# DeepFM on one core: the last tile's last three pairs as groups of one, and its closing code in smaller pieces

### What does this kernel compute?

```python
v_cat_rows = v_cat[fid, x_cat]                 # 26 fields, 64 numbers each, batch 1024
lin = bias + x_num @ w_num + lin_cat[fid, x_cat].sum(axis=1)
v = concatenate([x_num[:, :, None] * v_num, v_cat_rows], axis=1)
interactions = 0.5 * (v.sum(1)**2 - (v * v).sum(1)).sum(axis=1, keepdims=True)
deep_in = concatenate([x_num, v_cat_rows.reshape(1024, 26 * 64)], axis=1)
h = relu(deep_in @ W1 + b1)                    # 1024 wide
h = relu(h @ W2 + b2)                          # 512 wide
h = relu(h @ W3 + b3)                          # 256 wide
y = lin + interactions + h @ Wo + bo
```

### What was edited?

The last tile has eight groups: five of two pairs, then pairs 10, 11 and 12 alone. The semaphores of its gathers and the loops of GpSimd and ScalarE are changed to suit: the last two tiles stand outside the loops. The copy of the first half of h1, its turn and its split are done in two pieces of 256 columns. Layer 2 of the last tile has its own order, and its second half of the output is added up in another bank. VectorE adds b2 to both halves of h2 before it takes the low parts. The diff, cut to its core:

```diff
+LAST_BLOCKS = BLOCKS[:GROUPS - 2] + [[k] for k in range(2 * (GROUPS - 2), KB)]
+LAST_GROUPS = len(LAST_BLOCKS)
+SPLIT_GROUP = GROUPS - 2
...
-            def gather(t, p):
+            def gather(t, p, last=False):
                 pool.wait_ge(rows_ready, t + 1)
                 pool.sem_inc(gather_open, 1)
                 for f in range(FIELDS):
+                    g, n = divmod(f, 4)
                     pool.indirect_dma_start(
                         emb[p][:, f * ROW:(f + 1) * ROW], None, table,
                         bass.IndirectOffsetOnAxis(ap=rows[p][:, f:f + 1], axis=0),
-                    ).then_inc(gathered[p][f // 4], GATHERED)
+                    ).then_inc(gathered_alone[n // 2] if last and g == SPLIT_GROUP else gathered[p][g], GATHERED)
             gather(0, 0)
             pool.wait_ge(wnum_ready, 1)
             gather(1, 1)
-            with pool.Fori(0, (TILES - 2) // 2) as i:
+            def gather_over(t, p, last=False):
+                pool.wait_ge(x_turned, group_no(t - 1, 0))
+                pool.wait_ge(sum_done, t - 1)
+                pool.wait_ge(sq_done, t - 1)
+                gather(t, p, last)
+            with pool.Fori(0, (TILES - 4) // 2) as i:
                 for p in range(2):
-                    pool.wait_ge(x_turned, group_no(2 * i + p + 1, 0))
-                    pool.wait_ge(sum_done, 2 * i + p + 1)
-                    pool.wait_ge(sq_done, 2 * i + p + 1)
-                    gather(2 * i + p + 2, p)
+                    gather_over(2 * i + p + 2, p)
+            gather_over(TILES - 2, 0)
+            gather_over(TILES - 1, 1, last=True)
...
-            def turn_x(t, p, g, use):
-                pe.wait_ge(gathered[p][g], 2 * len(BLOCKS[g]) * GATHERED * use)
-                for n, k in enumerate(BLOCKS[g]):
+            def turn_x(t, p, g, use, last=False):
+                if last and g in (SPLIT_GROUP, SPLIT_GROUP + 1):
+                    pe.wait_ge(gathered_alone[g - SPLIT_GROUP], 2 * GATHERED)
+                elif last and g == LAST_GROUPS - 1:
+                    pe.wait_ge(gathered[p][GROUPS - 1], 2 * GATHERED * use)
+                else:
+                    pe.wait_ge(gathered[p][g], 2 * len(BLOCKS[g]) * GATHERED * use)
+                for n, k in enumerate(blocks(last)[g]):
...
-            def layer1_end(t, p, use, first, between=None):
-                g = GROUPS - 1
-                hi_products(t, p, g - 1, 0, first)
-                lo_products(t, p, g - 1, 0)
-                turn_x(t, p, g, use)
-                hi_products(t, p, g - 1, 1, first)
-                hi_products(t, p, g, 0, first)
-                lo_products(t, p, g, 0)
-                lo_products(t, p, g - 1, 1)
-                hi_products(t, p, g, 1, first)
-                if between:
-                    between()
-                lo_products(t, p, g, 1)
+            def layer1_end(t, p, use, first, last=False):
+                g = len(blocks(last)) - 1
+                hi_products(t, p, g - 1, 0, first, last)
+                lo_products(t, p, g - 1, 0, last)
+                turn_x(t, p, g, use, last)
+                hi_products(t, p, g - 1, 1, first, last)
+                if last:
+                    lo_products(t, p, g - 1, 1, last)
+                hi_products(t, p, g, 0, first, last)
+                lo_products(t, p, g, 0, last)
+                if not last:
+                    lo_products(t, p, g - 1, 1)
+                hi_products(t, p, g, 1, first, last)
+                lo_products(t, p, g, 1, last)
...
+            def tail_turn_h1(c0, c1, bank, done):
+                for n in range((c1 - c0) // P):
+                    mm = pe.transpose(bank[:, n * P:(n + 1) * P], h1[:, c0 + n * P:c0 + (n + 1) * P], ident[:, :])
+                mm.then_inc(done, 1)
+            def tail_hi(k, c0, bank):
+                half, n = divmod(k, BANK // P)
+                for w in (w2_hi, w2_lo):
+                    pe.matmul(bank[:, 0:H2 // 2], hT_hi[half][:, n * P:(n + 1) * P], w[:, k, c0:c0 + H2 // 2],
+                              start=(k == 0 and w is w2_hi), stop=False)
+            def tail_lo(k, c0, bank):
+                half, n = divmod(k, BANK // P)
+                return pe.matmul(bank[:, 0:H2 // 2], hT_lo[half][:, n * P:(n + 1) * P], w2_hi[:, k, c0:c0 + H2 // 2],
+                                 start=False, stop=(k == H1 // P - 1))
+            def tail_turn_h2(c0, bank, done):
+                for n in range(H2 // 2 // P):
+                    mm = pe.transpose(bank[:, n * P:(n + 1) * P], h2[:, c0 + n * P:c0 + (n + 1) * P], ident[:, :])
+                mm.then_inc(done, 1)
+            def tail_l3_hi(ks, hi):
                 for n, k in enumerate(ks):
                     for w in (w3_hi, w3_lo):
                         pe.matmul(Z[:, 0:H3], hi[:, n * P:(n + 1) * P], w[:, k, :], start=False, stop=False)
-                if between:
-                    between()
-                pe.wait_ge(h_lo_ready, split)
+            def tail_l3_lo(ks, lo):
                 for n, k in enumerate(ks):
                     mm = pe.matmul(Z[:, 0:H3], lo[:, n * P:(n + 1) * P], w3_hi[:, k, :], start=False,
                                    stop=(k == H2 // P - 1))
-                if ks[-1] == H2 // P - 1:
-                    mm.then_inc(l3_done, 1)
+                return mm
...
-                layer1_end(t, p, use, first, between=(lambda: turn_h1(t, 0, hT)) if last else None)
+                            layer3(3 * t)
+                    layer1(t, p, g, use, first, last)
+                if last:
+                    layer1(t, p, GROUPS - 2, use, first, last)
+                layer1_end(t, p, use, first, last)
...
-            ka, kb = range(0, H1 // P // 2), range(H1 // P // 2, H1 // P)
-            bank_a, bank_b = acc[1 - p][0], acc[p][0]
-            layer2(t, ka, bank_a, 0, H2 // 2, between=lambda: turn_h1(t, 1, xT[0]))
+            half_k, quarter = H1 // P // 2, H2 // 2
+            bank_a, bank_b = acc[1 - p][0], acc[1 - p][1]
+            pe.wait_ge(tail_h1_taken[0], 1)
+            tail_turn_h1(0, BANK // 2, hT, tail_turned[0])
+            pe.wait_ge(tail_h1_taken[1], 1)
+            tail_turn_h1(BANK // 2, BANK, xT[1], tail_turned[1])
             pe.wait_ge(z_free, t + 1)
             fm_numeric(p)
-            layer2(t, ka, bank_b, H2 // 2, H2)
-            layer2(t, kb, bank_a, 0, H2 // 2)
-            layer2(t, kb, bank_b, H2 // 2, H2, between=lambda: turn_h2(t + 1, xT[1], 0, H2 // 2))
+            pe.wait_ge(tail_hi_ready[0], 1)
+            for k in (0, 1):
+                tail_hi(k, 0, bank_a)
+            pe.wait_ge(tail_hi_ready[1], 1)
+            for k in (2, 3):
+                tail_hi(k, 0, bank_a)
+            pe.wait_ge(tail_h1_taken[2], 1)
+            tail_turn_h1(BANK, H1, xT[0], tail_turned[2])
+            for k in range(half_k):
+                tail_hi(k, quarter, bank_b)
+            pe.wait_ge(tail_lo_ready[0], 1)
+            pe.wait_ge(tail_lo_ready[1], 1)
+            for k in range(half_k):
+                tail_lo(k, 0, bank_a)
+            pe.wait_ge(tail_hi_ready[2], 1)
+            for k in range(half_k, H1 // P):
+                tail_hi(k, 0, bank_a)
+            for k in range(half_k):
+                tail_lo(k, quarter, bank_b)
+            pe.wait_ge(tail_lo_ready[2], 1)
+            for k in range(half_k, H1 // P):
+                mm = tail_lo(k, 0, bank_a)
+            mm.then_inc(l2_done, 1)
+            for k in range(half_k, H1 // P):
+                tail_hi(k, quarter, bank_b)
+            pe.wait_ge(tail_h2_ready[0], 1)
+            tail_turn_h2(0, xT[1], tail_turned[3])
+            for k in range(half_k, H1 // P):
+                mm = tail_lo(k, quarter, bank_b)
+            mm.then_inc(l2_done, 1)
             pe.wait_ge(total_ready, t + 1)
             layer3_bias(p)
-            layer3(3 * (t + 1), [0, 1], x_hi[0], x_lo[0], between=lambda: turn_h2(t + 2, hT, H2 // 2, H2))
-            layer3(3 * (t + 1) + 1, [2, 3], x_hi[1], x_lo[1])
+            pe.wait_ge(tail_hi_ready[3], 1)
+            tail_l3_hi([0, 1], x_hi[0])
+            pe.wait_ge(tail_h2_ready[1], 1)
+            tail_turn_h2(quarter, hT, tail_turned[4])
+            pe.wait_ge(tail_lo_ready[3], 1)
+            tail_l3_lo([0, 1], x_lo[0])
+            pe.wait_ge(tail_hi_ready[4], 1)
+            tail_l3_hi([2, 3], x_hi[1])
+            pe.wait_ge(tail_lo_ready[4], 1)
+            tail_l3_lo([2, 3], x_lo[1]).then_inc(l3_done, 1)
...
-            with act.Fori(0, (TILES - 2) // 2) as i:
+            with act.Fori(0, (TILES - 4) // 2) as i:
                 for p in range(2):
                     tile(2 * i + 2 + p, p)
+            tile(TILES - 2, 0)
             t, p = TILES - 1, (TILES - 1) % 2
-            take_h1(t, p)
-            h_part(3 * t + 1, hT[:, :], hT_hi[0][:, :])
-            h_part(3 * t + 2, xT[0][:, :], hT_hi[1][:, :])
+            tile(t, p, last=True)
+            def tail_hi(turned, bank, hi, done):
```

(156 more changed lines are left out.)

### Where does the old version spend its time?

The page is one execution under the profiler, slowest core; times in us unless marked ns, Lnnn a source line. Parts: engine busy times, 40 slices in busy tenths (PEclk is TensorE's granted clock), DMA queues, the critical chain, the costliest instruction groups (busy, mean ns, idle before and its releaser), DMA issues.

```text
span 289.3 us, 3386 instructions
## 1 busy us (share of the span) xinstructions
PE 244.4 (84%) x1168; PEld 194.1 (67%) x1168; DVE 119.5 (41%) x242; ACT 72.4 (25%) x125; POOL 203.8 (70%) x215
## 2 busy tenths in 40 slices
PE   0069778989699979989799979989799979979796
PEld 0047546868588858858588858868588858858585
DVE  2737645437431524226231525226231525127443
ACT  3436444413030402113030402113030412013041
POOL 4877777777777777777777777777777777777200
PEclk9997799999799999999799999999799999999999
DMA  6878888363233432333234332433333332333100
GB/s 212 265 206 219 240 240 231 21 108 28 25 35 26 30 26 34 27 27 27 26 34 27 26 27 32 28 26 27 26 27 27 26 27 28 28 28 27 17 2 1
DMA packets 11881, 18.38 MB, mean 64 GB/s; under 512 B 4096, under 2 KB 5504, under 8 KB 11872
## 3 DMA queue, kind: packets, MB, share of 16 engines
q0 software_dynamic: 6656, 6.94, 28.7%
q1 hardware_dynamic: 5216, 11.33, 12.0%
HBM read 18.25 MB, written 0.00 MB: 63 GB/s over the span
## 4 chain that ended last, share of the span: by engine, by line
POOL 47%; PE 21%; issue 16%; DMA 9%; DVE 4%; ACT 1%; POOLq 1%; ACTq 0%
POOL emb L254 47%; DMA emb<-in_table,rows 8%; PE acc L294 8%; PE acc L302 4%; DVE pair_sum L608 3%; PE xT L276 2%; PE Z L355 1%; PE Z L356 1%; PE Z L363 1%; PE acc L355 1%; DMA cat<-in_x_cat 1%; PE acc L356 1%; DVE x_lo L589 1%; ACT x_hi L468 1%; PE xT L342 1%
## 5 line engine op out<-in xcount | busy, mean ns | idle before, releaser
L254 POOL DMA_INDIRECT emb<-in_table,rows x208 | 202.8, 975 | 65.7 <-issue 61.9
L294 PE MATMUL acc<-w_hi,x_hi 128*128 128x512 f32 x208 | 90.4, 435 | 0.0
L294 PE MATMUL acc<-w_lo,x_hi 128*128 128x512 f32 x208 | 85.4, 410 | 0.0
L302 PE MATMUL acc<-w_hi,x_lo 128*128 128x512 f32 x208 | 67.2, 405 | 0.0
L589 DVE TENSOR_TENSOR x_lo<-xT,x_hi 128x256 fp32r<-128x256 f32 (+1 forms) x56 | 22.6, 404 | 103.1 <-ACT x_hi L468 102.9
L468 ACT ACTIVATE x_hi<-xT 128x256 fp32r<-128x256 f32 (+1 forms) x56 | 20.7, 369 | 166.2 <-PE xT L276 166.2
L276 PE MATMUL xT<-ident,emb 128*128 128x128 f32 x104 | 22.6, 293 | 41.6 <-DMA emb<-in_table,rows 40.9
L276 PEld LDWEIGHTS xT<-ident,emb 128*128 128x128 f32 x104 | 12.1, 142 | 55.5 <-DMA emb<-in_table,rows 39.3
L294 PEld LDWEIGHTS acc<-w_hi,x_hi 128*128 128x128 f32 x208 | 41.6, 200 | 8.6 <-ACT x_hi L468 1.2
L302 PEld LDWEIGHTS acc<-w_hi,x_lo 128*128 128x128 f32 x208 | 40.9, 197 | 9.4
L294 PEld LDWEIGHTS acc<-w_lo,x_hi 128*128 128x128 f32 x208 | 41.7, 200 | 6.8
(11 more groups left out here) (79 smaller groups left out, 178.5 us busy)
## 6 DMA issues: line engine op xcount, KB each, us to landing
raw<-in_W SPq DMA_DIRECT2D x18, 512.0 KB, 5.0
emb<-in_table,rows POOLq DMA_INDIRECT x208, 3.3
emb<-in_w_num SPq DMA_DIRECT2D x1, 504.8 KB, 4.1
raw<-in_v_num SPq DMA_DIRECT2D x1, 416.0 KB, 3.5
xnum<-in_x_num SPq DMA_DIRECT2D x8, 48.0 KB, 2.8
vectors_all<-in_vectors SPq DMA_DIRECT2D x1, 384.0 KB, 4.9
cat<-in_x_cat SPq DMA_DIRECT2D x1, 104.0 KB, 2.1
raw<-in_x_num_rows SPq DMA_DIRECT2D x1, 52.0 KB, 3.9
```

Source lines behind the costliest of these rows:

```text
L254: pool.indirect_dma_start(emb[p][:, f * ROW:(f + 1) * ROW], None, table, bass.IndirectOffsetOnAxis(ap=rows[p][:, f:f + 1], axis=0),).then_ ...
L294: pe.matmul(acc[p][h][:, :], x_hi[slot(p, g)][:, n * P:(n + 1) * P], w[:, k, h * BANK:(h + 1) * BANK], start=False, stop=False)
L302: mm = pe.matmul(acc[p][h][:, :], x_lo[slot(p, g)][:, n * P:(n + 1) * P], w1_hi[:, k, h * BANK:(h + 1) * BANK], start=False, stop=last and ...
```

### How long did it take before?

| What | Value |
|---|---|
| time, median of 3 | 294.15 us |
| span of the profiled execution | 289.3 us |
| busy: PE, POOL, DVE, ACT | 244.4, 203.8, 119.5, 72.4 us |
| chain that ended last: POOL, PE, issue, DMA | 47%, 21%, 16%, 9% |
| L254 gathers, 208 of them | 202.8 us busy, 975 ns mean |
| longest gather instruction on POOL from 20 to 50 us | 1.32 us |
| PE busy, 266 to 272 us, 272 to 278, 278 to 284, 284 to 290 | 4.38, 5.46, 6.00, 2.47 us |
| granted TensorE clock in these four | 1.00 |

### Faster or slower?

The kernel now needs 0.59% less time.

The changed kernel takes 291.80 us (median of 20 runs, 288.86 to 293.05) against 293.52 us for the kernel before (median of 20 runs, 290.36 to 294.76). The ratio is 0.9941, with a 95% interval from 0.9912 to 0.9969: the kernel is 0.6% faster, 1.7 us.

A forecast was written before the change was run, and what follows sets the result against it. GpSimd's unchanged gather stream was taken to bound the kernel until the last rows land. Gains of 1.35 (layer 2 sooner), 0.1 (its products) and 0.3 us (h2's end) sum to 1.75, giving 292.4 us, range 291.3 to 293.8.

The forecast's parts named there:

- the stream of gathers: GpSimd's gathers, one every 1.25 us, each landing 3.33 us after its start; claimed unchanged and to bound the gain.
- pairs 10 and 11 would be turned without a wait: TensorE, last tile: pair 10 turned before 268.7, its products and group 4's fill the 1.62 us wait; pair 11 follows.
- nine products would remain after pair 12 landed: TensorE, end of layer 1: 0.25 + 9 x 0.23 = 2.3 us after landing, both halves done by 275.1.
- layer 2 would start 1.35 us sooner: Last tile: with h1 copied and turned in halves, layer 2 starts near 276.0 in place of 277.34, winning 1.35 us.
- the order of the two h2 adds: VectorE, at the end: h2's second half no longer waits for the first half's 0.42 us low part; wins 0.3 us.
- the products of layer 2: TensorE: 48 products of 0.12 us keep it full as before, one small product moved ahead; 0.1 us.
- The strongest way to a slower kernel: GpSimd's last two tiles as straight code: ten gathers 0.38 us longer lose 3.8, giving 296.2 us; slower had chance 0.07.
- The price: GpSimd gathers took up to 1.32 us in straight code; ten at 0.38 us more would lose 3.8 us.
- The sum of 1.75 us: Whole kernel: gain from layer 2's sooner start 1.35, layer 2's products 0.1 and h2's end 0.3; 0.6%.
- The time of 292.4 us: Whole changed kernel: forecast time after a gain of 1.75 us, range 291.3 to 293.8; faster by over 0.5% had chance 0.60.

### Why was the prediction right?

The main cause of the gain is that layer 2 of the last tile starts sooner after GpSimd's last gather: 6.45 us after that gather's start in place of 7.94, 1.49 of the 1.84 us that the traces differ by from there to the end. The table gives the distances from the start of the last gather, in us, each from one trace:

| Kernel | copy of h1's first half starts | layer 2 starts | end |
|---|---|---|---|
| before | 5.84 | 7.94 | 19.9 |
| the groups of one pair alone | 5.10 | 7.19 | 19.23 |
| the rewritten closing code alone | 5.83 | 7.65 | 19.34 |
| whole change, first half of h1 in one piece | 5.11 | 7.10 | 18.77 |
| whole change, VectorE's second add behind the low part | 5.10 | 6.45 | 18.40 |
| whole change | 5.10 | 6.45 | 18.06 |

The groups of one pair end the first half of layer 1 sooner: in every kernel that has them the copy starts 0.73 or 0.74 us earlier. The small pieces shorten what stands between that copy and layer 2, from 7.94 - 5.84 = 2.10 us to 6.45 - 5.10 = 1.35. It takes both. With the groups alone layer 2 starts 0.75 us sooner, with the closing code alone 0.29, and together they win 0.45 more than that sum. The remaining 0.35 us lies after layer 2's start.

Point by point (a pair is two gathered fields of the last tile, and pairs 10, 11 and 12 are its last):

- The prediction said that the stream of gathers is not changed and bounds what can be won. The gathers start 1.25 us apart in both traces' last tile, and the last pair's landing (3.30 us after its gather's start) is now the link of the chain that releases TensorE.
- It said that pairs 10 and 11 would be turned without a wait and that nine products would remain after pair 12 landed, 2.3 us. TensorE waits 0.57 us in front of pair 12, where it had waited 1.62 us in front of pairs 10 and 11, and not in front of those two. From the landing at 276.14 to the start of the turn of h1 at 278.42 there are 2.28 us in the timeline; the chain of waits, which lets an operation begin only when the one before has ended, has the turn at 278.58, after 2.44 us.
- It said that layer 2 would start 1.35 us sooner; it was 1.49 us. This is the term that was sized too small. The copy of the first half started 277.94 - 272.84 = 5.10 us after the last gather's start, where 274.6 - 269.40 = 5.20 was forecast, and the turn and the ReLU of the first piece took 0.24 and 0.39 us, where the turn was put at 0.3.
- It gave 0.3 us for the order of the two h2 adds. With that order alone put back the end came 0.34 us later.
- It gave 0.1 us for the products of layer 2, which was too much. From layer 2's start to the end there are 11.96 us before and 11.61 with the whole change, but 18.40 - 6.45 = 11.95 with the order of the adds put back: 0.01 us is left for the products. TensorE has the same 48 of them in either order.
- The strongest way to a slower kernel was GpSimd's straight code for the last two tiles, priced by a gather instruction of 1.32 us in straight code at the start. With the loops alone changed the ratio was 0.9975 and, again, 1.0012, with 1 inside both intervals, and the last gather to the end took 19.89 and 19.96 us against 19.9. The price was read from 20 to 50 us alone: the trace before has gather instructions of 2.04 us at 7.07 and of 1.85 us at 51.26. But in none of the eight traces does one of more than 1.15 us start later than at 76.92 us, in a loop or in straight code. What the long ones have in common is neither the straight code nor the weights' transfers, the two that the prediction named, but what VectorE does when they start, as told at the end.

The sum of 1.75 us stood against 1.84 in the traces and 1.7 in the times; that it comes so close owes something to luck, as its terms missed by 0.14 and 0.04 one way and by 0.09 the other. The time of 292.4 us was counted from 294.15, the median of three runs; twenty runs of the kernel before gave 293.52, and 291.80 with the change. What the prediction did not see is that its terms don't add up separately: the 1.35 us was worked out for both parts at once, and neither part gives its share of it by itself. With groups of one pair and whole pieces of h1, ScalarE's copy (0.61), the turn (0.67) and the ReLU (0.61) are the chain; with the old groups and small pieces, TensorE's own products are the chain until 276.5 in that trace, and the pieces wait for them.

On the landing: the Trainium skill, "DMA: Bandwidth & Descriptors", section "Anatomy of one DMA — SWDGE (gpsimd) path", gives a fit of about 2.0 us and the bytes over 436e3 for a transfer that GpSimd issues; an estimate by that page for the 128 rows of 65 numbers of four bytes is 2.0 + 33,280 / 436e3 = 2.08 us, nearly all of it fixed. The trace shows more: 3.30 us from the instruction's start, of which 0.94 is the instruction itself, so 2.36 us after it. Each transfer is one field in either kernel, and a landing takes 3.33 us before and 3.30 after; the smaller groups only let TensorE begin with the fields that were issued first.

### What carries over to other kernels?

Where an engine takes its work in order, a wait for data should stand only in front of work that needs those data. In the kernel before, six products of an earlier group and a pair that had landed stood behind such a wait, and smaller groups at the end of the last tile moved them in front. When a wait is shortened, look at what then becomes the chain: the closing code with small pieces of a handover (copy, turn, ReLU) brought 0.29 us at layer 2's start while TensorE's products were the chain, and the pieces alone were worth 0.65 us once they were not. And where two single executions differ by more in a stage that the change doesn't touch than the change is worth, measure inside the trace, from the last event that the change can't move.

### What did the runs show that I had not expected?

The start of this kernel varies from one execution to the next by more than the change brings. GpSimd's last gather started between 269.40 and 273.67 us in eight traces of seven kernels, and at 271.31 and 270.44 us in the two traces of one and the same kernel. GpSimd's busy time differs by the same amounts: from 203.8 us in the trace of the kernel before to 208.1 with the groups alone, where the last gather is 4.27 us later. So the difference arises in single gather instructions, 0.94 us otherwise, that take up to 2.25 us in the first two tiles.

It does not take the weights' transfers to stretch them. The last transfer of a weight matrix is issued before 44 us in the kernel after and such a transfer lands within 4.8 us (median), yet gather instructions are long at 60.02 and 76.04 us too. VectorE's timeline shows what they have in common, here in the kernel after, with a late gather under a long reduction for comparison:

```profile
59.94 1.22 DVE L674 TENSOR_TENSOR w_lo<-raw,w_hi 128x1024 fp32r<-128x1024 f32 x1 [0.52 <-ACT w_hi L538]
60.02 1.96 POOL L259 DMA_INDIRECT emb<-in_table,rows  x1 [0.30 <-issue]
...
75.66 1.01 DVE L660 TENSOR_TENSOR raw<-raw 128x832 f32<-128x832 f32 x1
76.04 1.45 POOL L259 DMA_INDIRECT emb<-in_table,rows  x1 [0.30 <-issue]
...
265.27 3.34 DVE L703 TENSOR_REDUCE pair_sum<-emb 128x130 f32<-128x1690 f32 x1
265.34 0.95 POOL L259 DMA_INDIRECT emb<-in_table,rows  x1 [0.30 <-issue]
```

All 99 gather instructions of more than 1.15 us in the eight traces start while VectorE runs a TENSOR_TENSOR of 1.0 us or more whose two inputs both lie in the on-chip memory SBUF: the low parts of the weights, and the squares of the numeric factors. Where that instruction has a row of its own, the gather instruction ends 0.80 to 0.83 us after it: at 60.02 + 1.96 = 61.98 us where VectorE ended at 61.16, and at 77.49 where VectorE ended at 76.67. The 24 gather instructions of each trace that start under one of VectorE's long reductions, which have one input, take 0.95 us at most. Nor is a gather instruction long that starts together with such a TENSOR_TENSOR (at 27.93 against 27.90 us in the kernel after, 0.95 us) or in its last tenths. How many gathers are caught, and how early, depends on where they happen to fall among VectorE's instructions, and such instructions occur in the first two tiles only. This is read from the times; no run moved or shortened VectorE's instructions, so what they block in GpSimd, and what a kernel without the meeting would take, stays open.
